# A gated delta-rule block: the opening split into two token halves, decay tables by matmul

**Profile.** The page is one execution under the profiler, slowest core; times in us unless marked ns, Lnnn a source line. Parts: engine busy times, 40 slices in busy tenths (PEclk is TensorE's granted clock), DMA queues, the critical chain, the costliest instruction groups (busy, mean ns, idle before and its releaser), DMA issues. The chain is left out here.

```text
span 1043.7 us, 55547 instructions
## 1 busy us (share of the span) xinstructions
PE 958.5 (92%) x21832; PEld 609.1 (58%) x21832; DVE 840.5 (81%) x2191; ACT 618.9 (59%) x1922; POOL 330.7 (32%) x369
## 2 busy tenths in 40 slices
PE   6535799999999999999999999999999875999997
PEld 5213466666666666666666666666666654444446
DVE  4897888889999888889888888898898726576772
ACT  1124377776777777777767777777777641432320
POOL 2012244444453344444444344444444310000000
PEclk9857799999999999999999999999999985999999
DMA  4043344443333344344333333444433400255551
GB/s 140 11 141 100 134 121 122 130 126 119 109 106 112 121 122 118 124 120 129 110 106 106 121 122 121 122 124 128 110 106 111 118 27 21 80 165 192 182 169 41
DMA packets 98065, 119.73 MB, mean 115 GB/s; under 512 B 26448, under 2 KB 58576, under 8 KB 98032
## 3 DMA queue, kind: packets, MB, share of 16 engines
q1 hardware_dynamic: 98032, 119.26, 37.3%
HBM read 113.85 MB, written 5.37 MB: 114 GB/s over the span
## 5 line engine op out<-in xcount | busy, mean ns | idle before, releaser
L495 POOL TENSOR_TENSOR KQ<-dec,Q 128x256 f32<-128x256 f32 x256 | 219.4, 872 | 487.0 <-ACT Q L595 236.7
L1183 PE MATMUL pX<-hT,wh 128*128 (+1 forms) x512 | 254.4, 621 | 14.6 <-DVE Kr L883 12.4
L933 DVE TENSOR_TENSOR KQ<-dec,K 128x512 f32<-128x512 f32 (+1 forms) x256 | 181.5, 719 | 1.6 <-DMA dec<-decay_dram 1.3
L1183 PEld LDWEIGHTS pX<-hT,wh 128*128 128x128 f32 x512 | 91.0, 198 | 87.8 <-issue 87.6
L644 ACT COPY M<-pM 128x128 f32<-128x128 f32 x128 | 34.0, 265 | 162.1 <-PE pM L1310 162.1
L1310 PEld LDWEIGHTS pM<-X,A 32*32 32x32 f32 x4096 | 44.2, 107 | 80.8 <-issue 77.1
L883 DVE SCALAR_TENSOR_TENSOR Kr<-pX,cw,Kr 128x510 f32<-128x510 f32 (+2 forms) x96 | 71.0, 739 | 6.4 <-ACT Kr L571 5.1
L883 DVE SCALAR_TENSOR_TENSOR Vr<-pX,cw,Vr 128x510 f32<-128x510 f32 (+2 forms) x96 | 71.2, 741 | 3.8 <-ACT Vr L581 0.5
L883 DVE SCALAR_TENSOR_TENSOR Qr<-pX,cw,Qr 128x510 f32<-128x510 f32 (+2 forms) x96 | 70.7, 736 | 3.8
L1275 PEld LDWEIGHTS pW<-KQ 128*32 128x32 f32 x4096 | 45.7, 113 | 37.8 <-issue 28.1
L1675 DVE TENSOR_TENSOR hw<-rl,cwb 128x1024 f32<-128x1024 f32 x32 | 39.2, 1225 | 34.8 <-ACT rl L1586 34.7
(11 more groups left out here) (218 smaller groups left out, 1986.9 us busy)
## 6 DMA issues: line engine op xcount, KB each, us to landing
dec<-decay_dram SPq DMA_DIRECT2D x256, 256.0 KB
wh<-Wh_dram SPq DMA_DIRECT2D x128, 128.0 KB, 2.6
cwb<-route_dram SPq DMA_DIRECT2D x32, 512.0 KB, 4.0
wo<-Wo_dram SPq DMA_DIRECT2D x32, 128.0 KB, 6.8
w<-w_dram SPq DMA_DIRECT2D x64, 64.0 KB, 2.0
decay_dram<-lev SPq DMA_DIRECT2D x8, 256.0 KB, 4.4
decay_dram<-lev SPq DMA_DIRECT2D x1, 2048.0 KB, 7.8
lev<-wmod_dram SPq DMA_DIRECT2D x1, 1536.0 KB, 6.3
```

What stands on the lines that cost most here:

```text
L495: pool.tensor_tensor(later(KQ[:, lv, 1, :], s), later(dec[:, lv, :], s), later(Q[:, :], s), ALU.mult).then_inc(s_qscaled, 1)
L933: dve.tensor_tensor(to, f, of, ALU.mult).then_inc(s_scaled, 1)
L1183: last = pe.matmul(ps, wh[:, w, c, :], columns_of(u, c), start=c == 0, stop=c == DC - 1)
```

**Timings so far.**

| | before |
|---|---|
| time, median of 3 runs | 1046.12 us (1037.11 to 1051.72) |
| profiled execution: time | 1045.53 us |
| profiled execution: span | 1043.7 us |
| granted TensorE clock, mean | 0.953 of full |
| PE / DVE / ACT / POOL busy | 958.5 / 840.5 / 618.9 / 330.7 us |
| DMA read / written | 113.85 / 5.37 MB |

**Task.**

```
mod = (silu(c) @ wmod).reshape(4, 6, 1, 256)          # sa, ca, ga, sb, cb, gb
ga, gb = sign * max(|.|, 0.25)
h = layernorm(x) * (1 + ca) + sa
q, k, v = silu(short_conv(h @ Wq)), ...                # 16 heads of 128
g = -exp(A_log) * softplus(h @ Wf1 @ Wf2 + dt_bias)    # 8 groups per head
beta = sigmoid(h @ Wb)
step: S = S * exp(g_t); delta = beta_t * (v_t - k_t S); S += k_t delta; o_t = q_t S
y = rmsnorm(o * silu(h @ Wg + bg)) * norm_w
x = x + ga * (y @ Wo)
x = x + gb * experts(layernorm(x) * (1 + cb) + sb)
```

**Change tried.**

- The first 512 tokens are loaded, normalised, modulated and given their decay logits ahead of the other 512. Only the first 4 of the 12 row blocks of the modulation are computed at first; the others come later.
- Softplus is max(z, 0) + log1p(exp(-|z|)), with log1p as a polynomial of ten terms in place of a reciprocal and a series in u/(u + 2).
- The level tables are sums of the logarithms over segments: the softplus is transposed, multiplied with constant 0/1 matrices (`sums`) on TensorE, and ScalarE takes the exponential, per half.
- Unit 0's projections of K and Q are issued ahead of the second half's logits. Its decay tables go straight from `lev` to `dec`; the other units still read theirs from memory.
- The output gates `gates`, spread over the partitions with diagonal matrices and matmuls before, are written to memory and read back, broadcast, ahead of the experts.

```diff
+LOG1P = (1.0, -0.4999990242, 0.3332996241, -0.2495413359, 0.1967593894, -0.1530559166,
+         0.1060365334, -0.05695951898, 0.01985145423, -0.003244023373)
...
+    sums = np.zeros((P, 12, P), np.float32)
+    before, after = np.meshgrid(np.arange(P), np.arange(P), indexing="ij")
+    for k, lv in enumerate((0, 1, 2, 3, 4, 5, 6, 7, 4, 5, 6, 7)):
+        own = before >> lv == after >> lv
+        second = (after >> lv) % 2 if lv < LEVELS - 1 else np.full((P, P), k // 8)
+        sums[:, k, :] = own & np.where(second == 1, before <= after, before > after)
...
+            TABLES = ((pM2, (pW[:, 0:HALF], pW[:, HALF:], pM1, pM3)), (pM3, (pA, pM3)))
...
+                    sp.dma_start(x[:, 0:4, :], tokens[:, 0:4, :]).then_inc(s_x, 16)
                     sp.dma_start(cT[:, :, :], d["cT"].rearrange("(c p) b -> p c b", p=P)).then_inc(s_mod_in, 16)
-                    sp.dma_start(wmod[:, :, :], d["wmod"].rearrange("(c p) n -> p c n", p=P)).then_inc(s_mod_in, 16)
-                    sp.dma_start(x[:, :, :], d["x"].rearrange("(n p) f -> p n f", p=P)).then_inc(s_x, 16)
-                    sp.dma_start(consts[:, :], d["floats"]).then_inc(s_const, 16)
-                    sp.dma_start(masks[:, :], d["masks"]).then_inc(s_const, 16)
-                    for t, n in ((wf1[:, :, :], "Wf1"), (wb[:, :, :], "Wb")):
-                        sp.dma_start(t, d[n].rearrange("(c p) n -> p c n", p=P)).then_inc(s_gw, 16)
+                    sp.dma_start(wmod[:, :, 0:4 * P], wm[:, :, 0:4 * P]).then_inc(s_mod_in, 16)
+                    sp.dma_start(consts[:, :], d["floats"][:, 0:P + 32]).then_inc(s_const, 16)
+                    sp.dma_start(x[:, 4:8, :], tokens[:, 4:8, :]).then_inc(s_xb, 16)
...
+                    load_ck(first)
+                    load_cq(first)
+                    sp.dma_start(wmod[:, :, 4 * P:], wm[:, :, 4 * P:]).then_inc(s_modb, 16)
+                    sp.dma_start(wb[:, :, :], d["Wb"].rearrange("(c p) n -> p c n", p=P)).then_inc(s_wb, 16)
+                    sp.dma_start(sums.rearrange("p k t -> p (k t)"), d["floats"][:, P + 32:]).then_inc(s_sums, 16)
+                    sp.dma_start(masks[:, :], d["masks"]).then_inc(s_wb, 16)
+                    sp.dma_start(nw[:, :], d["norm_w"]).then_inc(s_wb, 16)
                     load_wv(first)
                     load_wg(first)
-                    load_ck(first)
-                    load_cq(first)
                     load_cv(first)
                     load_cg(first)
                     load_wo(first)
                     load_wk(at(None, 1), ahead=True)
                     load_wq(at(None, 1), ahead=True)
-                    for lv in range(LEVELS + 1):
-                        if lv < LEVELS:
-                            sp.wait_ge(s_lev, lv + 1)
-                            sp.dma_start(decay_dram[0:P, lv, :], lev[:, lv, 0:TU])\
-                              .then_inc(s_stored[lv % 2], 16)
-                        if lv:
-                            sp.wait_ge(s_stored[(lv - 1) % 2], 16 * ((lv - 1) // 2 + 1))
-                            load_decay(first, lv - 1)
+                    for lv in range(LEVELS):
+                        sp.wait_ge(s_lev, 4 if lv < 4 else 8)
+                        rows = lev[0:NG, lv, 0:TU].unsqueeze(1).to_broadcast([NG, GC, TU])
+                        sp.dma_start(dec[:, lv, :], rows).then_inc(s_dec[lv], 16)
+                    for k in range(2):
+                        sp.dma_start(decay_dram[0:P, 4 * k:4 * k + 4, :], lev[:, 4 * k:4 * k + 4, 0:TU])\
+                          .then_inc(s_stored[k], 16)
+                    sp.wait_ge(s_mod, 2)
+                    for k, r in enumerate((4, 10)):
+                        for c in range(DC):
+                            sp.dma_start(gate_dram[k, :, c * P:(c + 1) * P].rearrange("b p -> p b"), modT[:, r + c, :],
+                                         allow_slow_non_contiguous=True).then_inc(s_gates, 16)
+                    for k in range(2):
+                        sp.wait_ge(s_stored[k], 16)
...
+                    sp.wait_ge(s_gates, 64)
+                    sp.dma_start(gates[:, :, :, :].rearrange("p k b n -> p (k b n)"),
+                                 gate_dram.rearrange("k b n -> (k b n)").unsqueeze(0).to_broadcast([P, 2 * B * D]))\
+                      .then_inc(s_gates, 16)
...
+                    modulate_0(act, 0, 0, (0, 1))
+                    act.wait_ge(s_gp, 1)
+                    act.copy(f1[0], pM1).then_inc(s_f1c, 1)
+                    modulate_0(act, 0, 0, (2, 3))
+                    act.wait_ge(s_gw, 4 * 16)
+
+                    def softplus_inputs(hf, ps):
+
+                        act.activation(gu[hf], ps, ACT.Abs, bias=dtb[:, 0:1]).then_inc(s_exp1, 1)
+                        act.wait_ge(s_exp1, 3 * hf + 1)
+                        act.activation(gu[hf], gu[hf], ACT.Exp, scale=-1.0).then_inc(s_exp1, 1)
+                        act.activation(gr[hf], ps, ACT.Relu, bias=dtb[:, 0:1]).then_inc(s_exp1, 1)
+
+                    act.wait_ge(s_gp, 2)
+                    softplus_inputs(0, pM2)
+                    act.wait_ge(s_gp, 3)
+                    act.copy(f1[1], pW[:, 0:HALF]).then_inc(s_f1c, 1)
+                    act.wait_ge(s_gp, 4)
+                    softplus_inputs(1, pA)
...
-                    act.wait_ge(s_gps, 1)
-                    for k in range(2):
-                        for c in range(DC):
-                            r = 2 * k + c
-                            last = act.copy(gates[:, k, :, c * P:(c + 1) * P],
-                                            pM[:, r * HALF:(r + 1) * HALF].rearrange("p (b n) -> p b n", b=B))
-                    last.then_inc(s_gates, 1)
-                    act.wait_ge(s_sp, 1)
-                    act.activation(pre[:, :], v1[:, :], ACT.Exp, scale=nega[:, 0:1]).then_inc(s_a, 1)
-
-                    def tap_k(a):
+                    def level_tables(hf, banks):
+
+                        act.wait_ge(s_gT, hf + 1)
+                        act.copy(gT[:, :], banks[0]).then_inc(s_gTc, 1)
+                        act.wait_ge(s_exp1, 8)
+                        for k in range(8):
+                            g, blk = k // 4, k % 4
+                            act.wait_ge(s_gps, 8 * hf + k + 1)
+                            t = slice(hf * TU + blk * P, hf * TU + (blk + 1) * P)
+                            act.activation(lev[:, 4 * g:4 * g + 4, t],
+                                           banks[1][k % len(banks[1])].rearrange("p (l t) -> p l t", l=4), ACT.Exp,
+                                           scale=nega[:, 0:1]).then_inc(s_lev, 1)
...
+                        tap_k(a, ahead=True)
+                        tap_q(a, ahead=True)
+                        level_tables(0, TABLES[0])
+                        silu_k(a)
+                        square_k(a)
+                        silu_q(a)
+                        square_q(a)
+                        tap_v(a)
+                        level_tables(1, TABLES[1])
+                        silu_v(a)
...
-                    layer_norm(dve, s_ln, 0)
+                    statistics(dve, s_ln, 0)
+                    dve.wait_ge(s_xb, 16)
+                    statistics(dve, s_ln, 1)
+                    normalize(dve, 0)
...
-                    step(dve.tensor_scalar(v1[:, :], u[:, :], 2.0, None, ALU.add))
-                    step(dve.reciprocal(v1[:, :], v1[:, :]))
-                    step(dve.tensor_tensor(u[:, :], u[:, :], v1[:, :], ALU.mult))
-                    step(dve.tensor_tensor(v2[:, :], u[:, :], u[:, :], ALU.mult))
-                    step(dve.tensor_scalar(v1[:, :], v2[:, :], 1.0 / 15, None, ALU.mult))
-                    for k in (13, 11, 9, 7, 5, 3):
-                        step(dve.scalar_tensor_tensor(v1[:, :], v1[:, :], 1.0 / k, v2[:, :], ALU.add, ALU.mult))
-                    step(dve.scalar_tensor_tensor(v1[:, :], v1[:, :], 1.0, u[:, :], ALU.add, ALU.mult))
-                    step(dve.tensor_scalar(v2[:, :], gx[:, :], 0.0, None, ALU.max))
-                    dve.scalar_tensor_tensor(v1[:, :], v1[:, :], 2.0, v2[:, :], ALU.mult, ALU.add).then_inc(s_sp, 1)
-
-                    dve.wait_ge(s_exp1, 4)
-                    step(dve.tensor_scalar(beta[:, :, :, :], beta[:, :, :, :], 1.0, None, ALU.add))
-                    dve.reciprocal(beta[:, :, :, :], beta[:, :, :, :])
...
+                    def softplus(hf):
+
+                        v, u_, r = gv[hf], gu[hf], gr[hf]
+                        dve.wait_ge(s_exp1, 3 * hf + 2)
+                        step(dve.tensor_scalar(v, u_, LOG1P[-1], None, ALU.mult))
+                        for k in range(len(LOG1P) - 2, -1, -1):
+                            step(dve.scalar_tensor_tensor(v, v, LOG1P[k], u_, ALU.add, ALU.mult))
+                        dve.wait_ge(s_exp1, 3 * hf + 3)
+                        dve.tensor_tensor(v, v, r, ALU.add).then_inc(s_sp, 1)
...
-                    def level_tables(f):
-
-                        t = slice(f * TU, (f + 1) * TU)
```

(241 more changed lines are left out.)

19 lines of the change are left out of this document (4 added, 15 removed).

**After the run.** Slower: a run takes 2.6% more time than it did.

The changed kernel takes 1074.55 us (median; 1067.68 to 1078.32) beside 1048.89 us for the kernel before in the same comparison: 1.0264 times as long, with an interval of 1.0219 to 1.0309. It is slower, where the prediction said faster. The profiled execution took 1076.83 us with a span of 1074.9 us.

A forecast was written before the change was run, and what follows sets the result against it. The prediction took one dependent chain ahead of the loop to set the time there; 1046 us less 21 from that chain and 1 from nearly cancelling terms gave about 1024 us, between 1010 and 1040.

The forecast's parts named there:

- The chain of the opening: Ahead of the loop: one dependent chain shortens, first scaled keys at about 51 us instead of 72.59, 21 us gained.
- The nine series steps of the first half: First half's softplus, on 512 columns without the reciprocal: nine steps at about half the price, some 6 us.
- TensorE was to lose 8 to 15 us to the second half's tables: Ahead of the second unit's work: the second half's table matmuls take TensorE 8 to 15 us, a loss.
- The second unit's first tap: Second unit's convolution: no more 11 us wait for weights behind decay stores, of which about 4 us held TensorE.
- The gates' trip through memory: Output gates, written to memory and read back: it ends long before they are read; no time charged.
- The loop and the experts: Everything after the opening: they stay as they are, no change in time.
- The sum, 1046 - 21 - 1: Whole kernel: 1046 us, less 21 from the opening and 1 from two nearly cancelling terms, about 1024 us.
- The strongest way to the other side: Second half's softplus and lower-clock table matmuls delay first and second units 15 to 20 us more; time near 1041 us.

**Why the prediction was wrong.**

The main cause of the slowdown is the way the first unit's eight decay tables are copied straight from `lev` to `dec`, inside SBUF: 8 rows, each read sixteen times. Such a copy of 256 KB took 5.2 us (50 GB/s). All transfers of this part leave through one queue in program order. The second unit's convolution weights, 2 KB, stood behind those copies, two 1 MB stores, the gates' stores and a wait for the 1 MB stores to land. So the second unit's first tap, ScalarE's first step of that convolution, came at 119.33 us instead of 84.42 us, and from 90 to 110 us TensorE, VectorE, ScalarE and GpSimd ran nothing. Reading 128 rows once in those same eight copies, with nothing else changed (the first unit then gets the decays of other heads), brought the kernel from 1074.55 us, 1.0264 times the kernel before, to 1029.79 us, 0.9861 times; the tap came at 70.72 us and waited for nothing.

Point by point:

- The chain of the opening was to shorten by 21 us: right. The first scaled keys were forecast at about 51 us and came at 50.89 us instead of 72.59. The nine series steps of the first half took 6.51 us (forecast 6 us), those of the second half 6.50.
- TensorE was to lose 8 to 15 us to the second half's tables: right. From the transposes at 57.33 us to the last sum at 68.1 us it was 10.8 us.
- The second unit's first tap was no longer to wait for weights queued behind the decay stores, a gain: this is the step that failed. I saw that the kernel before lost about 4 us of TensorE's time to exactly this queue, and counted it as a gain because the stores of single levels left the path. I gave no price to what took their place ahead of the same 2 KB of weights: eight copies at 5.2 us each, two stores of 1 MB, four gate stores, and a wait of 12.0 us until the second 1 MB store had landed, 33.4 us after its issue. ScalarE's wait did not go from 11 us to nothing but to 48.5 us.
- The gates' trip through memory was to end long before they are read, and was priced at nothing: true, and beside the point. What mattered was not when the gates are read but what queues behind them. With the gates stored in pieces of 32 bytes the kernel took 1055.0 us: their 4-byte elements add about 20 us as the queue stands. With the first unit's tables through memory the same stores added about 12 us (1039.14 against 1026.97 us). Behind fast direct copies the first tap waited for nothing although they were still there.
- The loop and the experts were to stay as they are: right. Behind the second unit's first tap the span was 955.6 us (before: 959.3), and 954.8 us with the first unit's tables through memory and the gates in pieces of 32 bytes (1024.8 - 69.99).
- The sum, 1046 - 21 - 1: with tables through memory and gates in pieces of 32 bytes the kernel took 1026.97 us against a forecast of 1024. The kernel before took 1043.26 us beside it, so the gain was 16 us of the 22 forecast. The missing term was that of the transfers; where the other 6 us went is open. Of the nearness to 1024, some 3 us are only the kernel before coming out faster than the 1046 us forecast from.
- The strongest way to the other side was also misplaced: it had TensorE and VectorE late with the second half's work. In the changed kernel both had finished that work by 70 us (the last sum ended at 68.1) and then waited.

Why reading 8 rows is slow is not fully taken apart by these runs: the copy of 128 rows differs in the rows that are read and perhaps in how many DMA engines share the work. Two observations bear on it. The tables loaded from memory, also as 8 rows repeated sixteen times, reached GpSimd one every 2.0 to 3.2 us, each behind a store of its own, so the repetition alone is not what is slow. And the slow copies kept the DMA engines 40 to 50% busy, the fast ones 90%. The Trainium skill, page "SBUF — State Buffer", section "Door 1: The DMA port swizzle", says that DMA bandwidth depends on how many of 16 SBUF ports the partitions reach, some 27 GB/s each; by its table partitions 0 to 7 lie on two ports. The estimate by that page's figures would be 54 GB/s, and the trace, with 50 GB/s, agrees. The Trainium skill, page "DMA: Bandwidth & Descriptors", section "Rules for kernel authors", says that an outermost dimension of 8 confines a transfer to at most 8 engines; the busy share of 40 to 50% agrees with that. Fewer engines are not the whole of it: at 43% busy 49 GB/s is about 7 GB/s for each busy engine, and the fast copies' 380 GB/s at 90% busy is about 26. No run copied 8 rows from another place, or 8 rows once, so which property counts stays open.

**What to carry to other kernels.**

Before adding a transfer to a queue, ask what stands behind it in that queue and when that is needed; a load of 2 KB can hold up every engine, and a transfer whose result is wanted late can still be on the critical path. Price a transfer by rows and pieces, not by bytes alone: the same 256 KB took 5.2 us, or about 0.7 us (at 380 GB/s), by the rows it read. A load that was already waited for in the profile before (here by a first tap, 11 us) is the first place to look when transfers or waits are put ahead of it in its queue.

**What the hardware showed that was not expected.**

- Issuing a transfer is not free when earlier ones are outstanding. The first two of the slow copies of 256 KB were issued in 0.82 and 0.63 us, the median of the eight was 4.57 us: the issuing queue then moved nearly as slowly as the copies landed, one every 5.2 us. The same four gate stores took 2.10 us to issue with the first unit's tables through memory and 16.79 us in the changed kernel.
- Stores of 4-byte elements land late for their size: 2 KB each took 20.1 us (median, from issue to landing) in the changed kernel, where 4 KB in pieces of 32 bytes took 6.7 us in their place. Behind fast copies the 4-byte stores took 12.9 us; with the tables through memory the pieces of 32 bytes took 2.7 us.
- They also hold up other transfers: a 1 MB store issued just ahead of them landed 33.4 us after its issue, and 15.4 us after it with the pieces of 32 bytes in their place.
